# First scores behind pair 0, b_out/2 on GpSimd, and feed-forward work inside the attention loop of a one-core decoder layer

## Chip, core and metric

One core of a Trainium2 chip runs the whole layer. The metric is the device time of one execution in microseconds (us); lower is better. Before the change the median of three runs is 167.99 us.

## What is computed

A post-norm decoder layer for 16 sequences (b) of 128 tokens (t) and 128 features (d), in float32: a state-space mixer, cross attention with 16 heads of 8, and a feed-forward of 512 whose weights are ternary and whose activations are rounded to 8-bit steps.

```python
x = _layernorm(x + _L0_attn_ref(x, log_A, B_param, C_param, D_param, log_dt, ln_gamma, ln_beta, W_out, b_out))
x = _layernorm(x + _L0_xattn_ref(x, ctx, ctx, mask, W_q, W_k, W_v, W_o))
x = _layernorm(x + _L0_ffn_ref(x, w_gate, w_up, w_down))
# mixer: residual + (scan of the normalised x) @ W_out.T + b_out   (so x1 = norm(2 * x + y @ W_out.T + b_out))
# attention: softmax of scores clipped to +-50, per head, then @ W_o.T
def _act_quant(x):
    scale = 127.0 / clip(max(abs(x), axis=-1), 1e-05)
    return clip(round(x * scale), -128, 127) / scale
gate = silu(_bitlinear(x, w_gate)); up = _bitlinear(x, w_up)
return _bitlinear(gate * up, w_down)        # _bitlinear: _act_quant(x) @ ternary(w).T
```

## The kernel before

Each engine has its own instruction list, written out by hand, and semaphores tie them together. An instruction that waits holds up all that stands behind it in its engine's list. Sequences go in pairs (n = 0 to 7, two sequences bb = 0, 1 each; b = 2n + bb, also m in the feed-forward).

The front. The mixer is a convolution on TensorE (128 matmuls into PSUM tile PA). VectorE transposes its result into yT in four quarters (`turn`). x1 comes in five groups (`GROUPS`: sequences 0-1, 2-3, 4-7, 8-11, 12-15). For each, TensorE puts b_out into a PSUM bank (`out_bias`, a product of the identity `idt` with b_out) and adds yT @ W_out (`out_weights`); VectorE forms 2 * xp + that, and its mean and variance (`first_residual`); GpSimd forms the norm's factors (`norm_terms`); ScalarE normalises (`first_norm`; VectorE does the last group); TensorE transposes (`x1_turn`), ScalarE copies to x1T (`x1T_evac`), TensorE projects the queries of a pair (`project`), ScalarE copies them to QT (`query_evac`). xp, the input in the order of the convolution, is loaded by a DMA that SyncE issues behind that of Tz, and lands while the convolution runs.

The attention loop. For each sequence TensorE computes 16 score products into PA (`score`), ScalarE takes the exponential of all 2048 columns (`exp_batch`, into Tz), VectorE clips it in two halves (`clip_half`), TensorE multiplies by the values (`weigh_half`, into PB1 or PB2) and ScalarE copies out (`os_evac`). Then, a pair at a time and one or two rounds late: transposes to tokens (`to_tokens`), division (`normalise`), transposes back (`to_heads`), a copy (`ot_evac`), W_o (`out_project`), the residual with statistics (`residual`), the norm (`norm2`) and the largest magnitude of each token (`x2_max`). score(b) waits until exp_batch(b - 1) has emptied PA.

The feed-forward. `scales` turns the largest magnitudes of the first `EARLY` pairs, and later of the others, into factors; `x_scale` multiplies and rounds x into xm; `x_turn` transposes it, `xq_evac` copies it; `gate_up` makes gate and up products in PA; `silu` and `gated` form h; `h_scales` finds its scale; `h_scale` rounds it, `h_turn` and `hq_evac` transpose and copy it; `down` is the last product and, on VectorE, the last residual with statistics. GpSimd norms and SyncE stores. TensorE's loop over pairs is gate_up(2n+2), gate_up(2n+3), down(n-1), x_turn(n+2), h_turn(2n), h_turn(2n+1); VectorE's is gated, h_scales(n), down(n-1).

Of the kernel before, what the change touches and what calls it, by code (L numbers as in the profile page):

```python
# [5 lines left out]
B, T, D = 16, 128, 128  # L6
# [11 lines left out]
def program(nc, xrev, xprm, ctxT, mask, rmask, heads_w, ssm, drow, rows, wfn, out):  # L18
# [6 lines left out]
    EARLY = PAIRS - 2  # L25
# [3 lines left out]
    with ctx:  # L29
# [15 lines left out]
        neghalf = sb("neghalf", [128, B])  # L45
        ones = sb("ones", [128, 128])
# [50 lines left out]
        am, amc, sx, cg, ff, ff127 = (sb(n, [128, B]) for n in ("am", "amc", "sx", "cg", "ff", "ff127"))  # L97
        mdn = sb("mdn", [128, 1])
# [40 lines left out]
        var0, rstd0, nb0_ready, nb1_ready, xhat_ready, z_ready, u_dve, u_act, pb_zero = sems("var0 rstd0 nb0_ready nb1_ready xhat_ready z_ready u_dve u_act pb_zero")  # L139
# [13 lines left out]
        scales_ready, xm_ready, xt_done, xq_ready, gu_done, th_ready, h_ready = sems(  # L153
            "scales_ready xm_ready xt_done xq_ready gu_done th_ready h_ready")
# [47 lines left out]
        def _(pool):  # L202
# [51 lines left out]
            spread_v(1)  # L254
            for i, g5 in enumerate(GROUPS):
# [3 lines left out]
                if i == 4:  # L259
                    break  # L260
# [29 lines left out]
        def _(act):  # L290
# [726 lines left out]
```

## Time and profile before

| | us |
|---|---|
| median of 3 runs (lowest to highest) | 167.99 (167.67 to 168.63) |
| profiled execution, its own time | 169.66 |
| its span in the profile | 167.9 |
| busy in it: VectorE / TensorE / ScalarE / GpSimd | 124.4 / 117.2 / 107.5 / 65.6 |
| mean granted TensorE clock (1 is full) | 0.878 |

The span is what the rows of the trace are measured in, from its own start. No engine is busy throughout; the program goes through stages with different limits, so the shares are read stage by stage.

### The profile page before, as it was taken

The page shows a single profiled execution, that of the slowest core. Times are in us where ns is not written, and L with a number is a line of the kernel's source. Part 1 is how long each engine was busy: PE and PEld are TensorE (multiplying, and loading weights), DVE is VectorE, ACT ScalarE, POOL GpSimd, SP SyncE. Part 2 cuts the span into 40 slices and gives each one's busy share as a digit, 9 for nine tenths or more (in the row PEclk, how much of TensorE's full clock was granted, in tenths as well). Part 3 has the DMA queues.
Part 4 walks back from the last instruction along what each step waited for, and adds up shares of the span by engine and source line. Part 5 has one row for each costly group of instructions (what it writes and reads, how often), then busy time and mean ns, then how long its engine had stood idle before and what let it go on. Part 6 is the DMA issues. An engine that isn't in the chain of part 4 may idle for free.

```text
span 167.9 us, 4831 instructions
## 1 busy us (share of the span) xinstructions
PE 117.2 (70%) x1908; PEld 85.8 (51%) x1908; DVE 124.4 (74%) x375; ACT 107.5 (64%) x191; POOL 65.6 (39%) x103
## 2 busy tenths in 40 slices
PE   0026975998583888899999989867249866665540
PEld 0025654995451676676877767734027443334430
DVE  6699999825936334559889798796687999999831
ACT  3596399600466556587777856826758989997420
POOL 8389992001663001024344264042110555555552
PEclk9999998589879569999999999999855999998555
DMA  4880589300000000000000000000000000010000
GB/s 82 263 318 19 147 266 425 125 4 0 0 0 4 0 0 4 4 2 4 4 2 4 4 4 0 4 0 0 4 0 2 2 31 31 31 35 31 31 31 31
DMA packets 3583, 8.18 MB, mean 49 GB/s; under 512 B 645, under 2 KB 1798, under 8 KB 3434
## 3 DMA queue, kind: packets, MB, share of 16 engines
q1 hardware_dynamic: 3386, 7.07, 12.3%
q10 hardware_dynamic: 176, 0.82, 1.5%
q8 instruction: 15, 0.25, 0.5%
q14 instruction: 6, 0.05, 0.1%
HBM read 6.75 MB, written 1.13 MB: 47 GB/s over the span
## 4 chain that ended last, share of the span: by engine, by line
DVE 36%; PE 34%; ACT 18%; issue 4%; POOL 3%; DMA 2%; SPq 1%; DVEq 0%; POOLq 0%
PE PA L740 15%; PE PB L740 13%; ACT Tz L363 7%; DVE st L484 6%; DVE sm L683 5%; DVE U L675 5%; DVE U L696 3%; ACT x L304 2%; PE PB L943 2%; DMA cbd<-drow 2%; ACT U L324 2%; DVE mv L487 2%; DVE U L613 2%; DVE Tz L595 2%; ACT KM L314 1%
## 5 line engine op out<-in xcount | busy, mean ns | idle before, releaser
L363 ACT ACTIVATE Tz<-PA 128x2048 f32<-128x2048 f32 x16 | 30.1, 1879 | 15.6 <-PE PA L740 15.6
L595 DVE TENSOR_SCALAR Tz<-Tz 128x1024 f32<-128x1024 f32 x32 | 21.6, 698 | 12.1 <-ACT Tz L363 12.1
L740 PE MATMUL PA<-QT,KM 32*128 32x128 f32 x512 | 20.5, 300 | 3.6 <-ACT Tz L363 3.6
L740 PEld LDWEIGHTS PA<-QT,KM 32*128 32x128 f32 x512 | 17.4, 202 | 7.6 <-issue 7.6
L943 PE MATMUL PB<-Ws,U 128*128 128x128 f32 x64 | 12.0, 334 | 11.3 <-ACT U L434 11.2
L740 PE MATMUL PB<-Tz,vx 128*32 128x128 f32 x512 | 18.0, 281 | 1.2 <-DVE Tz L595 1.2
L249 POOL COPY vx<-Vc 128x128 f32<-128x128 f32 x16 | 8.6, 537 | 23.2 <-PE PB L740 22.5
L943 PEld LDWEIGHTS PB<-Ws,U 128*128 128x128 f32 x64 | 8.5, 166 | 14.6 <-ACT U L434 14.6
L304 ACT ACTIVATE x<-x,nb,rs 128x128 f32<-128x128 f32 x20 | 8.7, 514 | 10.8 <-POOL nb L262 10.8
L740 PEld LDWEIGHTS PB<-Tz,vx 128*32 128x32 f32 x512 | 13.3, 112 | 3.9 <-DVE Tz L595 1.7
L740 PE MATMUL PB<-x1T,Ws 128*128 128x256 f32 (+1 forms) x24 | 12.4, 604 | 3.6 <-ACT Vc L317 2.5
L265 POOL TENSOR_SCALAR ve<-mv 128x2 f32<-128x2 f32 x8 | 3.4, 428 | 27.2 <-DVE mv L487 27.2
L434 ACT ACTIVATE U<-U,sm 128x512 f32<-128x512 f32 x16 | 10.7, 714 | 4.5 <-DVE sm L689 4.5
L740 PE MATMUL PA<-Wt,xqT 128*128 128x512 bf16 x32 | 10.9, 439 | 3.4 <-DVE U L613 2.5
L740 PE MATMUL PB<-X,P 65*8 65x16 f32 x256 | 3.3, 223 | 13.0 <-ACT X L299 11.4
L284 POOL TENSOR_SCALAR U<-U,mv,rs 128x128 f32<-128x128 f32 x14 | 11.3, 804 | 1.4
L231 POOL TENSOR_SCALAR ve<-mv 128x4 f32<-128x4 f32 (+1 forms) x9 | 3.1, 350 | 21.9 <-DVE mv L487 21.6
L675 DVE TENSOR_TENSOR U<-U,PA 128x512 f32<-128x512 f32 x16 | 10.1, 669 | 2.0 <-ACT U L426 2.0
L426 ACT ACTIVATE U<-PA,cg 128x512 f32<-128x512 f32 x16 | 10.3, 682 | 1.7 <-PE PA L740 1.7
L441 ACT ACTIVATE hq<-PB 128x512 bf16<-128x512 f32 x16 | 9.5, 594 | 2.0 <-PE PB L943 2.0
L277 POOL TENSOR_SCALAR ve<-mv 128x2 f32<-128x2 f32 x8 | 1.8, 227 | 21.7 <-DVE mv L487 21.7
L683 DVE TENSOR_REDUCE sm<-U 128x2 f32<-128x1024 f32 x8 | 9.8, 1219 | 0.2
(107 smaller groups left out, 268.2 us busy)
## 6 DMA issues: line engine op xcount, KB each, us to landing
Tz<-kpad SPq DMA_DIRECT2D x1, 2048.0 KB, 10.8
x<-xrev SPq DMA_DIRECT2D x4, 256.0 KB, 4.1
x1T<-ctxT SPq DMA_DIRECT2D x2, 512.0 KB, 7.7
xp<-xprm SPq DMA_DIRECT2D x1, 1024.0 KB, 12.9
out<-U SPq DMA_DIRECT2D x8, 128.0 KB, 1.9
Wf<-wfn ACTq DMA_DIRECT2D x1, 768.0 KB, 4.8
Ws<-heads_w SPq DMA_DIRECT2D x1, 384.0 KB, 6.9
rowsB<-rows SPq DMA_DIRECT2D x1, 192.0 KB, 6.4
```

The source lines that it names most:

```text
L284: ins = g.tensor_scalar(yo[:, n % 2, bb, :], s3[:, n % 2, bb, :], mv3[:, n % 2, bb, 0:1], rs3[:, n % 2, bb:bb + 1], ALU.subtract, ALU.mult)
L304: ins = a.activation(x[:, b, :], x[:, b, :], ACT.Identity, scale=rs[:, b:b + 1], bias=nb[:, b:b + 1])
L363: a.activation(Eb[:, h:h + 2, :].rearrange("p u k -> p (u k)"), PA[:, :], ACT.Exp, scale=float(DH) ** -0.5).then_inc(exped, 1)
L426: a.activation(th[:, m % 2, :], PA[:, 1024 * (m % 2):1024 * (m % 2) + 512], ACT.Silu, scale=cg[:, m:m + 1]).then_inc(th_ready, 1)
L434: a.activation(hm[:, bb, :], hp[:, n % 2, bb, :], ACT.Copy, scale=sm[:, n % 2, 3, bb:bb + 1], bias=MAGIC).then_inc(hm_ready, 1)
L441: a.activation(hq[:, (m // 2) % 2, m % 2, :, :], PB[m % 2][:, :].rearrange("p (c t) -> p c t", c=4), ACT.Copy, bias=-MAGIC).then_inc(hq_re ...
L484: k = mark(v.bn_stats(st[:, b, :], x[:, b, :]))
L595: v.tensor_scalar(Eb[:, u % 4, :], Eb[:, u % 4, :], E50, EM50, ALU.min, ALU.max).then_inc(clipped, 1)
L675: v.tensor_tensor(hp[:, n % 2, bb, :], th[:, bb, :], PA[:, o + 512:o + 1024], ALU.mult).then_inc(h_ready, 1)
L683: need(mark(v.tensor_reduce(s[:, 0, :], hp[:, n % 2, :, :], AX.X, ALU.max, apply_absolute_value=True)))
L740: return t.matmul(o, l, r, start=start, stop=stop)
L943: ins = t.transpose(PB[m % 2][:, 128 * c:128 * c + 128], hm[:, m % 2, 128 * c:128 * c + 128], idt)
```

## The change

Front: `out_bias` is gone. GpSimd halves b_out and adds it to xp (VectorE then forms 2 * (xp + b_out/2)), and its norm factors come behind these adds. Only groups 0 and 1 are normalised and transposed ahead of score(0); query projection of pair 1, and the groups 2, 3 and 4, come between the products of the loop's first two rounds. VectorE normalises the last two groups instead of one.

Junction: `EARLY` falls from 6 pairs to 5. Scales, half of x_scale(0) and x_turn(0) stand inside the last round of attention, ahead of the last exponential on ScalarE; the table of Silu is loaded by a one-column activation; gate/up products and gated products of pair 0 stand between the last attention steps.

Feed-forward: the scale of h becomes min(127 / max|h|, hcap), with hcap from a table made by `scales` (two small VectorE operations in place of five), and the scale of the down product (od) is formed by GpSimd. x_scale is divided: VectorE writes the first sequence of a pair, ScalarE the second.

```diff
-    EARLY = PAIRS - 2
+    EARLY = PAIRS - 3
-        W_BANK = [0, 1, 2, 3, 3]
+        W_BANK = [0, 1, 2, 3, 0]
...
+            pool.wait_ge(ld_xp, 16)
+            for i in range(4):
+                s = slice(4 * i, 4 * i + 4)
+                signal(g.tensor_tensor(xp[:, s, :], xp[:, s, :],
+                                       bhalf[:, :].unsqueeze(1).to_broadcast([128, 4, D]), ALU.add), xb_ready, i + 1)
...
+            def down_scale(n):
+                pool.wait_ge(hmax_ready, n + 1)
...
+                for bb in range(2):
+                    b = 2 * n + bb
+                    ins = g.tensor_scalar(od[:, n % 2, bb:bb + 1], sm[:, n % 2, 0, bb:bb + 1], cod[:, b:b + 1],
+                                          odmin[:, :], ALU.mult, ALU.max)
...
+            x_scale(0)
+            exp_batch(B - 1)
+            xq_evac(0)
...
+            def x_scale(n):
+                dve.wait_ge(scales_ready, 1 if n < EARLY else 2)
+                if n >= 2:
+                    dve.wait_ge(xt_done, n - 1)
+                v.tensor_scalar(xm[:, n % 2, 0:128], X2[:, 2 * n, :], sx[:, 2 * n:2 * n + 1], MAGIC,
+                                ALU.mult, ALU.add).then_inc(xm0_ready, 1)
...
-                need(mark(v.tensor_tensor(s[:, 1, :], s[:, 0, :], ff[:, f], ALU.mult)))
-                need(mark(v.tensor_scalar(s[:, 1, :], s[:, 1, :], QMIN, None, ALU.max)))
-                k = mark(v.reciprocal(s[:, 2, :], s[:, 1, :]))
-                mark(v.tensor_scalar(od[:, n % 2, :], s[:, 1, :], mdn[:, :], None, ALU.mult))
-                need(k)
-                v.tensor_tensor(s[:, 3, :], s[:, 2, :], ff127[:, f], ALU.mult).then_inc(sc_ready, 1)
+                need(mark(v.reciprocal(s[:, 2, :], s[:, 0, :])))
+                v.scalar_tensor_tensor(out=s[:, 3, :], in0=s[:, 2, :], scalar=127.0, in1=hcap[:, 2 * n:2 * n + 2],
+                                       op0=ALU.mult, op1=ALU.min).then_inc(sc_ready, 1)
...
             for n in range(1, PAIRS):
+                if n + 1 < PAIRS:
+                    x_scale(n + 1)
                 gated(2 * n)
                 gated(2 * n + 1)
                 h_scales(n)
                 down(n - 1)
+                if n == 1:
+                    x2_max(PAIRS - 1)
+                    scales(EARLY, PAIRS)
...
             def x_turn(n):
-                pe.wait_ge(xm_ready, n + 1)
+                pe.wait_ge(xm0_ready, n + 1)
+                pe.wait_ge(xm1_ready, n + 1)
...
-            for i in range(4):
-                out_bias(i)
...
+            for i in range(5):
+                out_weights(i)
+            x1_turn(0)
+            project(0)
+            x1_turn(1)
+            score(0)
+            project(1)
```

In the lists below, a row names the line, the operation, the tile written and the tiles read. First TensorE behind the convolution. In the list before, `Ws,yT` are products of W_out, `rowsB,Ws` is the bias, `Ws,x1` transposes of x1, `x1T,Ws` a query projection and `QT,KM` the first score:

```order
L740 MATMUL PB2<-Ws,yT 128x128 x4
L813 MATMUL PA<-Ws,x1 128x128 x2
L740 MATMUL PB3<-Ws,yT 128x128 x4
L740 MATMUL PB0<-x1T,Ws 128x256
L813 MATMUL PA<-Ws,x1 128x128 x2
L740 MATMUL PB1<-x1T,Ws 128x256
L740 MATMUL PB3<-rowsB,Ws 128x512
L740 MATMUL PB3<-Ws,yT 128x128 x4
L813 MATMUL PA<-Ws,x1 128x128 x4
L740 MATMUL PB2<-x1T,Ws 128x256
L813 MATMUL PB3<-Ws,x1 128x128 x4
L740 MATMUL PA<-QT,KM 128x128 x16
```

and now, from the first product of W_out on:

```order
L796 MATMUL PB0<-Ws,yT 128x128 x2
L796 MATMUL PB1<-Ws,yT 128x128 x2
L796 MATMUL PB2<-Ws,yT 128x128 x4
L796 MATMUL PB3<-Ws,yT 128x128 x4
L796 MATMUL PB0<-Ws,yT 128x128 x4
L863 MATMUL PA<-Ws,x1 128x128 x2
L796 MATMUL PB1<-x1T,Ws 128x256
L863 MATMUL PA<-Ws,x1 128x128 x2
L796 MATMUL PA<-QT,KM 128x128 x16
L796 MATMUL PB1<-x1T,Ws 128x256
L796 MATMUL PA<-QT,KM 128x128 x16
```

The first score moved up from behind the transposes of group 3 to behind those of group 1.

Second, ScalarE in the last round of attention. Before, `Tz<-PA` is the last exponential, `U<-X2,sx` x_scale, `xqT` its copy:

```order
L363 ACTIVATE Tz<-PA 128x2048
L370 ACTIVATE U<-PB1 128x256
L370 ACTIVATE U<-PB2 128x256
L376 ACTIVATE U<-PB0 128x256
L412 ACTIVATE U<-X2,sx 128x128 x2
L420 ACTIVATE xqT<-PB2 128x256
L412 ACTIVATE U<-X2,sx 128x128 x2
L376 ACTIVATE U<-PB0 128x256
L426 ACT_TABLE_LOAD
L426 ACTIVATE U<-PA,cg 128x512 x2
```

and now, from the copy of PB0 (ot_evac of pair 5) on:

```order
L403 ACTIVATE U<-PB0 128x256
L413 ACTIVATE U<-X2,sx 128x128
L390 ACTIVATE Tz<-PA 128x2048
L420 ACTIVATE xqT<-PB0 128x256
L458 ACT_TABLE_LOAD
L458 ACTIVATE scrap<-neghalf 128x1
L397 ACTIVATE U<-PB1 128x256
L426 ACTIVATE U<-PA,cg 128x512
L397 ACTIVATE U<-PB2 128x256
```

Half of x_scale(0) moved ahead of the last exponential, and the table load from behind the last ot_evac to right behind the exponential and xq_evac(0).

Third, VectorE in a round of the feed-forward. Before, from gated (`U<-U,PA`) over the scale of h (`sm`) to the down residual (`U<-PB3,od,X2`) and its statistics:

```order
L675 TENSOR_TENSOR U<-U,PA 128x512 x2
L683 TENSOR_REDUCE sm<-U 128x2
L684 TENSOR_TENSOR sm<-sm,ff 128x2
L685 TENSOR_SCALAR sm<-sm 128x2
L686 RECIPROCAL sm<-sm 128x2
L687 TENSOR_SCALAR od<-sm,mdn 128x2
L689 TENSOR_TENSOR sm<-sm,ff127 128x2
L696 SCALAR_TENSOR_TENSOR U<-PB3,od,X2 128x128 x2
L484 BN_STATS st3<-U 128x6 x2
L487 BN_AGGR mv3<-st3 128x2 x2
```

and now the same round, with x_scale (`U<-X2,sx`) of a later pair behind the statistics:

```order
L684 TENSOR_SCALAR U<-X2,sx 128x128
L693 TENSOR_TENSOR U<-U,PA 128x512 x2
L743 TENSOR_REDUCE sm<-U 128x2
L746 RECIPROCAL sm<-sm 128x2
L747 SCALAR_TENSOR_TENSOR sm<-sm,hcap 128x2
L756 SCALAR_TENSOR_TENSOR U<-PB3,od,X2 128x128 x2
L517 BN_STATS st3<-U 128x6 x2
L520 BN_AGGR mv3<-st3 128x2 x2
```

TensorE's list of a round is as before (gate/up, down, x_turn, h_turn twice):

```order
L796 MATMUL PA<-Wt,xqT 128x512 x4
L796 MATMUL PB3<-Wt,hq 128x128 x8
L943 MATMUL PB2<-Ws,U 128x128 x2
L1011 MATMUL PB0<-Ws,U 128x128 x4
L1011 MATMUL PB1<-Ws,U 128x128 x4
```

The x_scale that VectorE does for x_turn moved in from ScalarE's list, and stands behind the residual of the down product that precedes x_turn.

## Rows read from the trace of the kernel before

**Rows 1.** the page, part 2: granted TensorE clock in 40 slices, tenths
```profile
PEclk9999998589879569999999999999855999998555
```

**Rows 2.** timeline, front: start us, us, engine, line, operation, out<-in, count, [idle before<-releaser]
```profile
36.76 1.31 DVE L565 STREAM_TRANSPOSE yT<-PA 128x512 f32<-128x512 f32 x2 [3.58 <-PE PA L740]
...
39.96 0.42 DVE L575 SCALAR_TENSOR_TENSOR x<-xp,PB 128x256 f32<-128x256 f32 x1 [1.89 <-PE PB L740]
...
41.35 0.23 POOL L231 TENSOR_SCALAR ve<-mv 128x2 f32<-128x2 f32 x1 [14.84 <-DVE mv L487]
...
44.75 0.88 ACT L304 ACTIVATE x<-x,nb,rs 128x128 f32<-128x128 f32 x2
...
51.77 0.70 PE L740 MATMUL PB<-x1T,Ws 128*128 128x256 f32 x2 [0.69 <-ACT x1T L347]
...
55.06 1.96 PE L740 MATMUL PA<-QT,KM 32*128 32x128 f32 x32
```

**Rows 3.** timeline of SyncE's queue, issue of xp
```profile
19.55 0.51 SPq L191 DMA_DIRECT2D xp<-xprm  x1
```

**Rows 4.** the page, part 6: landing of xp, median us from issue
```profile
xp<-xprm SPq DMA_DIRECT2D x1, 1024.0 KB, 12.9
```

**Rows 5.** groups of GpSimd instructions: count | busy us, mean ns | idle before
```profile
L284 POOL TENSOR_SCALAR U<-U,mv,rs 128x128 f32<-128x128 f32 x14 | 11.3, 804 | 1.4
...
L249 POOL COPY vx<-Vc 128x128 f32<-128x128 f32 x16 | 8.6, 537 | 23.2 <-PE PB L740 22.5
```

**Rows 6.** timeline, the scores of batches 5 and 15 on TensorE
```profile
73.13 1.17 PE L740 MATMUL PA<-QT,KM 32*128 32x128 f32 x32
...
106.25 1.17 PE L740 MATMUL PA<-QT,KM 32*128 32x128 f32 x32 [0.53 <-ACT Tz L363]
```

**Rows 7.** timeline, from attention to feed-forward, VectorE and ScalarE
```profile
106.14 1.29 DVE L595 TENSOR_SCALAR Tz<-Tz 128x1024 f32<-128x1024 f32 x2 [0.20 <-ACT Tz L363]
...
107.48 1.88 ACT L363 ACTIVATE Tz<-PA 128x2048 f32<-128x2048 f32 x1 [0.82 <-PE PA L740]
...
112.46 0.14 DVE L713 TENSOR_SCALAR mdn<-mw 128x1 f32<-128x1 f32 x1
...
113.47 0.69 ACT L412 ACTIVATE U<-X,sx 128x128 f32<-128x128 f32 x2 [0.57 <-DVE sx L667]
...
116.94 1.28 ACT L426 ACT_TABLE_LOAD   x1
...
124.73 1.33 ACT L434 ACTIVATE U<-U,sm 128x512 f32<-128x512 f32 x2 [1.31 <-DVE sm L689]
```

**Rows 8.** timeline, feed-forward rounds, TensorE and VectorE
```profile
125.51 1.97 PE L943 MATMUL PB<-Ws,U 128*128 128x128 f32 x8 [2.39 <-ACT U L434]
...
129.82 0.63 PE L925 MATMUL PB<-Ws,U 128*128 128x128 f32 x2
...
134.66 0.60 DVE L696 SCALAR_TENSOR_TENSOR U<-PB,od,X 128x128 f32<-128x128 f32 x2
...
135.56 1.27 PE L943 MATMUL PB<-Ws,U 128*128 128x128 f32 x8 [1.49 <-ACT U L434]
...
137.81 0.61 PE L740 MATMUL PB<-Wt,hq 128*128 128x128 bf16 x8
...
138.26 0.39 PE L925 MATMUL PB<-Ws,U 128*128 128x128 f32 x2
...
139.25 0.61 DVE L696 SCALAR_TENSOR_TENSOR U<-PB,od,X 128x128 f32<-128x128 f32 x2
...
140.57 1.25 DVE L675 TENSOR_TENSOR U<-U,PA 128x512 f32<-128x512 f32 x2
```

**Rows 9.** stretches: length, busy us (count) of PE, PEld, DVE, ACT, POOL; clock, DMA, GB/s
```profile
120.50:130.40 9.90, 7.08 (x28) 3.98 (x26) 8.29 (x30) 6.47 (x12) 0.93 (x2) 0.50 0.01 2
131.00:151.00 20.00, 13.65 (x97) 7.67 (x94) 19.14 (x62) 18.90 (x40) 11.15 (x18) 1.00 0.08 27
152.20:153.90 1.70, 0.00 (x0) 0.00 (x0) 1.56 (x10) 1.03 (x3) 0.65 (x1) 1.00 0.10 34
```

More of the change, by code:

```diff
@@ new lines, in _ @@
+            mark(v.tensor_scalar(odmin[:, :], mdn[:, :], QMIN, None, ALU.mult))
+            scales(0, EARLY)
+            x_scale(0)
+            residual(PAIRS - 3)
+            clip_half(4 * PAIRS - 2)
+            clip_half(4 * PAIRS - 1)
+            normalise(PAIRS - 2)
+            norm2(PAIRS - 3)
+            x2_max(PAIRS - 3)
+            x_scale(1)
+            gated(0)
+            residual(PAIRS - 2)
+            gated(1)
+            normalise(PAIRS - 1)
+            norm2(PAIRS - 2)
@@ L710, in norm3 @@
                 ins.then_inc(y_ready, 2)
[L713 to L718 removed]
+            h_scales(0)
             residual(PAIRS - 1)
[L720 removed]
             x2_max(PAIRS - 2)
             norm2(PAIRS - 1)
[L723 to L725 removed]
             for n in range(1, PAIRS):
+                if n + 1 < PAIRS:
+                    x_scale(n + 1)
                 gated(2 * n)
@@ L936, in gate_up @@
                 ins.then_inc(gu_done, 1)
+            for i in range(5):
[5 more added lines that the diff above has]
+            project(1)
+            pe.wait_ge(vx_set, 4)
+            pe.wait_ge(q_ready, 2)
+            for n in range(PAIRS):
+                last = n + 1 == PAIRS
+                score(2 * n + 1)
+                if n == 1:
+                    x1_turn(4)
+                if last:
+                    x_turn(0)
+                if n >= 2:
+                    out_project(n - 2)
+                weigh_half(4 * n)
+                weigh_half(4 * n + 1)
+                if n == 0:
+                    x1_turn(2)
+                if n == 1:
+                    pe.wait_ge(x1T_ready, 5)
+                if n >= 1:
+                    to_tokens(n - 1)
+                if not last:
+                    score(2 * n + 2)
+                    if n == 0:
+                        x1_turn(3)
+                        pe.wait_ge(x1T_ready, 3)
+                        project(2)
+                    if n >= 1:
+                        to_heads(n - 1)
+                else:
+                    pe.wait_ge(exped, 2 * PAIRS)
+                    gate_up(0)
+                weigh_half(4 * n + 2)
+                weigh_half(4 * n + 3)
+                if n + 3 < PAIRS:
+                    project(n + 3)
+            gate_up(1)
+            pe.wait_ge(xq_ready, 1)
+            to_heads(PAIRS - 2)
+            out_project(PAIRS - 2)
+            to_tokens(PAIRS - 1)
+            x_turn(1)
+            to_heads(PAIRS - 1)
+            out_project(PAIRS - 1)
             def h_turn(m):
```

274 lines of the change are left out of this document (121 added, 153 removed).

## The prediction

> **What bounds the kernel now.** I read the page first, then the timeline stage by stage, since the page's shares are means over four stages with different limits. Its clock row [rows 1] is below 9 tenths in the stretches that the change touches: ahead of the attention's rounds, where they turn into the feed-forward, and at the end.
>
> Front, 36.7 to 57. After the convolution TensorE writes four bias products into PSUM ahead of the W_out products, so VectorE, which has finished two transposes at 36.76 + 1.31 = 38.07, sits idle for 1.89 us until 39.96. Then five groups of x1 go one behind the other through residual, norm, transpose and query projection, and only then comes the first score, at 55.06; it ran 1.96 us because the clock had fallen to half [rows 2]. The reader is to see that score(0) needs pair 0 alone, while it waits for all.
>
> Rounds, 57 to 106. From score(5) at 73.13 to score(15) at 106.25 there are five rounds of 6.62 us [rows 6] in which TensorE never stops. What starts these rounds earlier moves everything behind them.
>
> Feed-forward, 125 to 158. One round is 4.59 us: the down residual starts at 134.66 and again at 139.25 (the rows stand for six such rounds). VectorE is busy in 19.14 of 20.00 us there, ScalarE in 18.90, TensorE in 13.65: it works from the h transposes at 135.56 to the end of the x transposes at 138.65, 3.09 us, and then pauses 1.5 us in each round until ScalarE has the next scaled h [rows 8, 9].
>
> **The change part by part.** I work in the times of before; the profiled execution took 169.66 us, 1.76 more than its span, and the median of the runs is 167.99. I add the sum of the differences to the median.
>
> 1. Bias products gone, b_out/2 on GpSimd. VectorE's first residual can start at 38.1, not 39.96: -1.85. GpSimd must have added b_out/2 to xp by then. xp was issued at 19.55 and landed 12.9 us later, at 32.45 [rows 3, 4]; GpSimd is idle then, for 14.84 us up to 41.35 [rows 2]. The four adds (128x512 each) are not in the trace. Bounds from the nearest rows: the strided copy of 128 elements, 0.54 each, is one-input and partly contended; scaled by columns it gives 2.1, less where part of it is fixed, so I take 0.7 as the floor; the two-operation pass over 128 elements, 0.80, gives 3.2 [rows 5]. I take 1.3, nearer the plain copy, since an add is one operation: done at 32.45 + 5.3 = 37.8, ahead of the first norm (39.4), cost nothing. GpSimd's norm terms are queued behind all four adds, so at 3.2 each they would end at 45.4. The Trainium skill (GPSIMD Engine Reference, section 3.1, measured 4497 ns for an add of 2048 columns) gives by my estimate 1.1 to 1.2 us for 512; by it the sum is the same. Its section 4.1 speaks against such adds, which belong on VectorE by that rule.
>
> 2. Score(0) behind pair 0. The normalisations of group 1 started at 44.75 [rows 2]; with the 1.85 they start at 42.9 and end at 43.8. W_out products 3 and 4 now stand ahead of the first x1 transposes but end by 43.0. Then a copy of x1T, the query projection (0.70) and two more copies, each under the 0.44 of one normalisation, with hand-overs: score(0) at 45.9 [rows 2]. That is 9.2 us earlier.
>
> 3. What was passed over comes back in rounds 0 and 1. exp(0) 47.1 to 49.0 (1.88 each [rows 7]); a query copy and the four normalisations of group 2 (twice 0.88) stand ahead of exp(1): 51.05. score(2) 53.0, exp(2) 54.2 to 56.1; the copies of group 3 and of the query (1.0) hold up project(3) and with it score(3) to 57.85; exp(3) 59.05 to 60.95; the copy of group 4 (0.6) holds up the first token transposes and score(4) to 62.25; exp(4) ends at 65.3, score(5) starts at 65.55 against 73.13. So of 9.2 us 1.6 are spent, and **7.6** stay. This is at full clock; TensorE has pauses up to 1.75 us here, and each score at half clock costs 0.8 more (1.96 against 1.17 [rows 2, 6]), so 5.5 is the low end.
>
> 4. Feed-forward begun in attention. Scales for five pairs are computed behind the clips of batch 14, which end at 106.14 + 1.29 = 107.43. The old chain from mdn to the scaled x took 1.0 us (112.46 to 113.47); with two small operations more, 1.3. ScalarE's half of x_scale(0) stands ahead of exp(15), so exp(15) moves from 107.48 to 109.1 [rows 7], and x_turn(0), which stands behind score(15) on TensorE, waits as long; out_project(5) and the weighing of batch 14 are queued behind it. That is 1.65 us given away. Gained: the table load of Silu (1.28, at 116.94 on the path) now lies beside TensorE's and VectorE's work, and two gate/up products come early. On VectorE out_project(5), done at 110.3, is followed by residual(5) and the last two clips, 1.3 each [rows 7]: 112.95. Then its new list, with a round's durations: normalise 0.8, norm2 0.65, maximum 0.45, half x scale 0.3, gated 0.65, residual 1.3, gated 0.65, normalise 0.8, norm2 0.6, the reduction 1.25, the scale 0.3, together 7.75: the scale of h for pair 0 at 120.7 against 124.7 [rows 7]. That is 3.9 us earlier.
>
> 5. A new ring in the feed-forward rounds. VectorE now writes half of xm(n+2), but in its own list this stands behind down(n-1); on TensorE x_turn(n+2) stands right behind down(n-1) and ahead of h_turn(n). So TensorE must wait in every round for VectorE's down residual, statistics and x scale: 139.25 to 140.57 is 1.32, plus one 128x128 pass (0.61 / 2 = 0.3), plus hand-overs 0.1: 1.72 us. Before, ScalarE wrote it long ahead. Behind the wait are queued x_turn, eight h transposes, gate/up and the next down: from the rows 137.81 + 0.61 - 135.56 = 2.86, plus 0.3 for the x transposes; I take 3.13, as the second four h transposes no longer wait. Round: **4.85** against 4.59 (ends: 4.75 and 5.0) [rows 8]. VectorE's own list becomes shorter by 0.1 (three small operations off, 0.4; x scale on, 0.3), which is worth nothing under the ring. The two small od operations on GpSimd lie in its idle time.
>
> 6. Entry into the ring. x_scale(2) stands behind norm2 of the last pair: 124.15, so h_turn(0) starts at 124.85 against 125.51 [rows 8], and the 3.9 us are down to 0.7. TensorE has paused 3 us there, so I take half clock in round 0, as before: from the h transposes at 125.51 to the x transposes at 129.82 + 0.63 it took 4.94 us, against 3.09 at full clock (135.56 to 138.65). Down(0) ends at 129.3; VectorE adds the last maximum and three pairs' scales (1.5) to the 1.62: x_turn(3) at 132.45; a round partly at half clock: x_turn(4) at 138.9; three rounds of 4.85: x_turn(7) at 153.45; from there 3.1 to the end of down(5), 1.3 down, 1.3 gated, 1.55 scale: the last scale at 160.6 against 157.7. So stages 4 to 6 **lose 2.9**.
>
> 7. Clock. Pauses of 1.5 left it at 1.00 through 20 us, the pause of 1.70 from 152.2 was followed by 0.50 [rows 9]. The new pause is 1.72 in every round, so I expect one more round at half clock: 4.94 - 3.09, **+1.8**.
>
> Sum: -7.6 + 2.9 + 1.8 = -2.9; 167.99 - 2.9 = **165.1**.
>
> **Rivals.** (a) No further round at half clock: 163.3. For it: the pauses exceed 1.5 by little. (b) More of it: two or three rounds more, or the first scores too: 166.9 to 170. For it: the row at 152.2. (c) Slower: the adds cost 3.2 us each; then GpSimd's first norm starts at 45.4 instead of 39.4 and score(0) is 6 us later: 171. It decides from 2.5 us an add, where the gain is gone (39.4 + 2.9 - 32.45 over four). For it: the 0.80 row; against: that row does two operations with two scalars per partition. (d) The ring does not close, because xm is written in time: VectorE's list sets 4.5 us, the 2 us that pair 1's scale comes earlier remain: 167.99 - 7.6 - 2.0 - 0.6, about 158. Against: the order of both engines. (e) The change does not start the scores early, since a bank or a buffer still binds score(0) to later groups: 167.99 + 4.7 = 172.7; the listed waits name none, so this is under (c) in chance.
>
> **How the numbers follow.** Forecast 42%, (a) 16%, (b) 22%, (c) and (e) 9%, (d) 11%. A measurement can tell about 0.5%, that is 167.15 to 168.83. Faster: 40 + 16 + 11 and 8 of (b) = 0.75; same: 2 + 7 of (b) + 2 of (c) = 0.11; slower 0.14. The range reaches from 161.3 to 168.5: it leaves out (d), the late adds and the worst of (b).
>
> **What would show it.** Step 1: VectorE's first residual at 38 and GpSimd's adds over before 39.4; wrong if they are longer than 1.7. Steps 2 and 3: first score near 46, score(5) near 65.5. Step 4: exp(15) 1.6 us later behind score(15) than now, TensorE idle behind score(15). Step 5: TensorE waits 1.7 us in front of x_turn for VectorE and none in front of h_turn, rounds of 4.75 to 5.0; if rounds are 4.5, (d) holds. Step 7: the clock row of the feed-forward. The prediction fails if rounds 0 and 1 carry more waits than the three I named, or if half clock returns in most rounds.

## The result and the profile after

The changed kernel takes 159.09 us (median of four runs, 157.77 to 162.14) against 167.83 (167.02 to 168.63) for the kernel before beside it: a ratio of 0.945, 95% interval [0.935, 0.956]. Forecast were 165.1 and a range of 161.3 to 168.5, so the sign was right and the gain is three times the one forecast, 8.7 us instead of 2.9. Six more runs, taken later (e5 below), make the median of all ten 159.5; that is the number to set the experiments against. A ratio compares only the fast runs of both kernels (within 1.5% of the fastest of the same kernel); the medians given are over all runs, and over the fast runs alone they would lie 0 to 1.7 us lower. The profiled execution took 157.77 with a span of 156.0, the fastest of the ten, while the one of before lay 1.8 above its median: their spans differ by 11.9 us, of which 8 to 9 are the change.

The page's clock row of the changed kernel answers to [rows 1]:

```profile
PEclk9999999969999999999999999999598799999855
```

The low stretches at the first scores are gone, the one at the turn into the feed-forward is shorter.

Timeline of its front and of scores 5 and 15 (start us, us, engine, line, operation, out<-in, count, idle before<-releaser), against [rows 2, 6]:

```profile
31.77 5.54 POOL L265 TENSOR_TENSOR xp<-xp,bhalf 128x512 f32<-128x512 f32 x4 [5.45 <-DMA xp<-xprm]
...
35.80 1.31 DVE L598 STREAM_TRANSPOSE yT<-PA 128x512 f32<-128x512 f32 x2 [3.79 <-PE PA L796]
...
37.39 0.42 DVE L608 SCALAR_TENSOR_TENSOR x<-xp,PB 128x256 f32<-128x256 f32 x1 [0.27 <-PE PB L796]
...
38.77 0.23 POOL L236 TENSOR_SCALAR ve<-mv 128x2 f32<-128x2 f32 x1 [1.46 <-DVE mv L520]
...
44.91 1.17 PE L796 MATMUL PA<-QT,KM 32*128 32x128 f32 x32 [0.62 <-ACT x1T L374]
...
63.85 1.17 PE L796 MATMUL PA<-QT,KM 32*128 32x128 f32 x32
...
96.95 1.17 PE L796 MATMUL PA<-QT,KM 32*128 32x128 f32 x32 [0.54 <-ACT Tz L390]
```

VectorE's transposes begin at 35.80 instead of 36.76, since the convolution in front of them, which the change does not touch, ended 0.96 earlier in this execution; add that to compare. The first residual waits 0.27 us, not 1.89. GpSimd has added b_out/2 by 37.31 and then waits 1.46 us for its first norm. Score(0) is at 44.91 and ran at the full clock (1.17 us, against 1.96 [rows 2]), score(5) at 63.85.

Timeline of the turn into the feed-forward, against [rows 7]:

```profile
99.31 0.40 ACT L413 ACTIVATE U<-X,sx 128x128 f32<-128x128 f32 x1 [1.96 <-DVE sx L678]
...
99.62 1.86 ACT L390 ACTIVATE Tz<-PA 128x2048 f32<-128x2048 f32 x1
...
110.57 0.16 DVE L747 SCALAR_TENSOR_TENSOR sm<-sm,hcap 128x2 f32<-128x2 f32 x1
```

From here I carry times over to those of before by the distance of score(15), 106.25 - 96.95 = 9.30. The last exponential follows its score by 2.67 us (1.23 before), and the scale of h for pair 0 is done at 110.73, that is 120.0 in the times of before.

TensorE's x transposes (L943) and h transposes (L1011) of rounds 0, 1, 2, 4 and 5, and one round of VectorE, against [rows 8] (round n begins with the x transposes of pair n + 2; behind them stand the h transposes of pair n):

```profile
114.39 0.44 PE L943 MATMUL PB<-Ws,U 128*128 128x128 f32 x2 [1.81 <-DVE U L684]
114.67 1.04 PE L1011 MATMUL PB<-Ws,U 128*128 128x128 f32 x8
...
120.15 0.69 PE L943 MATMUL PB<-Ws,U 128*128 128x128 f32 x2 [3.01 <-DVE U L684]
120.63 1.92 PE L1011 MATMUL PB<-Ws,U 128*128 128x128 f32 x8
...
125.77 0.44 PE L943 MATMUL PB<-Ws,U 128*128 128x128 f32 x2 [1.68 <-DVE U L684]
...
134.51 0.44 PE L943 MATMUL PB<-Ws,U 128*128 128x128 f32 x2 [1.70 <-DVE U L684]
...
136.56 0.62 PE L796 MATMUL PB<-Wt,hq 128*128 128x128 bf16 x8
...
138.89 0.44 PE L943 MATMUL PB<-Ws,U 128*128 128x128 f32 x2 [1.70 <-DVE U L684]
...
137.14 0.16 DVE L747 SCALAR_TENSOR_TENSOR sm<-sm,hcap 128x2 f32<-128x2 f32 x1
137.25 0.61 DVE L756 SCALAR_TENSOR_TENSOR U<-PB,od,X 128x128 f32<-128x128 f32 x2
...
138.58 0.25 DVE L684 TENSOR_SCALAR U<-X,sx 128x128 f32<-128x128 f32 x1
138.75 1.28 DVE L693 TENSOR_TENSOR U<-U,PA 128x512 f32<-128x512 f32 x2
...
141.62 0.61 DVE L756 SCALAR_TENSOR_TENSOR U<-PB,od,X 128x128 f32<-128x128 f32 x2
```

The ring is there: TensorE waits for VectorE's half of xm in every round, 1.70 us in the later ones, 1.81 ahead of round 0 and 3.01 ahead of round 1 (round 0 also holds, on VectorE, the last maximum and the scales of the last three pairs, 1.3 us). But a round takes 4.37 us, 134.51 to 138.89, not 4.85, and no wait stands in VectorE's row of operations from 137.25 to 141.62: its own list is as long as the ring. Down ends on TensorE at 137.18, VectorE gets to its residual at 137.25. The stretches, against [rows 9]:

```profile
112.00:126.00 14.00, 7.51 (x48) 5.20 (x47) 11.48 (x40) 10.73 (x20) 6.23 (x13) 0.85 0.03 11
126.00:141.00 15.00, 9.80 (x79) 6.92 (x80) 14.45 (x39) 13.97 (x28) 11.68 (x21) 1.00 0.08 27
```

The clock (third number from the end) is 1.00 in the rounds with the pause of 1.70. It was at half, the lower of its two levels (1.2 and 2.4 GHz), at the turn and in round 1, where the eight h transposes took 1.92 us; in round 0, where they took 1.04, it was at the full one.

### The profile page after: what moved, and what is told of

Same layout as the page of the kernel before. It is cut to its first block, busy times and chain, and to the rows that moved or that the text cites. A ratio compares the mean times of both kernels' runs of the same rounds, so it can differ in the third digit from the quotient of the medians.

```text
span 156.0 us, 4835 instructions
## 1 busy us (share of the span) xinstructions
PE 104.5 (67%) x1894; PEld 79.8 (51%) x1898; DVE 124.1 (80%) x366; ACT 102.8 (66%) x180; POOL 77.5 (50%) x122
## 4 chain that ended last, share of the span: by engine, by line
PE 35%; DVE 23%; ACT 17%; issue 10%; DMA 8%; POOL 4%; ACTq 0%; DVEq 0%; POOLq 0%
PE PA L796 14%; PE PB L796 14%; ACT Tz L390 7%; DMA Tz<-kpad 7%; PE PB L1011 4%; DVE st L517 4%; DVE U L693 2%; DVE U L648 2%; DVE Tz L630 2%; ACT X L326 2%; ACT U L473 2%; PE PB L943 2%; DVE U L756 2%; DVE sm L743 2%; ACT x L331 2%
## 5 line engine op out<-in xcount | busy, mean ns | idle before, releaser
L796 PE MATMUL PA<-QT,KM 32*128 32x128 f32 x512 | 18.8, 282 | 4.0 <-ACT QT L382 1.7
L796 PEld LDWEIGHTS PA<-QT,KM 32*128 32x128 f32 x512 | 15.9, 186 | 8.0 <-issue 7.2
L277 POOL TENSOR_SCALAR ve<-mv 128x2 f32<-128x2 f32 x8 | 4.0, 497 | 28.2 <-DVE mv L520 28.2
L796 PE MATMUL PB<-Tz,vx 128*32 128x128 f32 x512 | 17.5, 276 | 0.1
L254 POOL COPY vx<-Vc 128x128 f32<-128x128 f32 x16 | 7.7, 480 | 19.1 <-PE PB L796 18.5
L331 ACT ACTIVATE x<-x,nb,rs 128x128 f32<-128x128 f32 x16 | 7.1, 528 | 10.3 <-POOL nb L274 10.3
L796 PE MATMUL PB<-x1T,Ws 128*128 128x256 f32 (+1 forms) x24 | 11.4, 561 | 3.5 <-ACT Vc L344 2.0
L943 PE MATMUL PB<-Ws,U 128*128 128x128 f32 x16 | 3.7, 314 | 13.3 <-DVE U L684 13.3
L1011 PE MATMUL PB<-Ws,U 128*128 128x128 f32 x64 | 10.3, 311 | 2.5 <-ACT U L473 2.5
L1011 PEld LDWEIGHTS PB<-Ws,U 128*128 128x128 f32 x64 | 8.6, 160 | 3.1 <-ACT U L473 3.1
L237 POOL TENSOR_TENSOR rs<-ve,neghalf 128x4 f32<-128x4 f32 (+1 forms) x9 | 9.3, 1037 | 0.8
L943 PEld LDWEIGHTS PB<-Ws,U 128*128 128x128 f32 x16 | 1.7, 148 | 15.2 <-DVE U L684 15.2
```

What stands on the lines that cost most here:

```text
L237: signal(g.tensor_tensor(rs[:, s], ve[:, s], neghalf[:, s], ALU.pow), ready, i + 1)
L331: ins = a.activation(x[:, b, :], x[:, b, :], ACT.Identity, scale=rs[:, b:b + 1], bias=nb[:, b:b + 1])
L796: return t.matmul(o, l, r, start=start, stop=stop)
L1011: ins = t.transpose(PB[m % 2][:, 128 * c:128 * c + 128], hm[:, m % 2, 128 * c:128 * c + 128], idt)
```

## Experiments

Medians are of six runs each (twelve for e2). The kernel before, beside them, had 168.0 us in the group of e1 to e4, 168.1 in that of e5 to e8, and 167.2 in that of e9 to e12, so across groups differences under 1 us tell little.

**e1, the new front alone; e2, the rest alone.** e1 keeps the functions of before from the scales on (lists of junction and feed-forward, five small operations, both halves of x scale on ScalarE):

```
-    EARLY = PAIRS - 3
+    EARLY = PAIRS - 2
...
-            x_scale(0)
-            exp_batch(B - 1)
-            xq_evac(0)
...
```

> The change's front alone: bias on GpSimd, first score behind pair 0, later x1 groups in the loop's first rounds. The junction with the feed-forward, the scales and the feed-forward rounds are those of before. Theory (the front brought most of the gain, since score(5) came 8.3 us earlier in the changed kernel's trace than in the one of before, less the 0.9 by which that execution's convolution ended sooner): 160 us, 0.947 to 0.957 of before, score(0) near 45 to 46, the stretch from score(5) to the end as before. Rival (the front brought only the 7.0 or less that is left if the clock falls in its first scores, and the feed-forward brought the rest): 161.5 us or more, 0.96 or above.

Measured: 159.62 us, ratio 0.954 [0.949, 0.959]. e2 has instead the order, banks and bias products of before in front, and the new lists behind.

> The front of before with the change's junction, scales and feed-forward rounds. Theory (VectorE's list sets a round of 4.37 us, so this part is a gain): 1 to 2.5 us under before, 165.5 to 167, ratio 0.985 to 0.995; rounds of 4.35 to 4.4. Rival (what the prediction held, the new ring and the entry to it lose 2.9 us, half clock 1.8 more): 170.7 to 172.7 us, ratio 1.017 to 1.028, rounds of 4.75 to 5.0.

Measured: 168.6 us, ratio of the comparison 0.997 [0.992, 1.002]: not the loss of the rival, and of the theory's gain at most the low end. The front alone has nearly the whole gain (159.62 against 159.5 with everything), and the other half of the change is worth between a gain of 1.3 us and a loss of 0.3. What of the front's gain is the bias and what the earlier score no run separates; in the changed kernel's trace the first residual came 1.6 us earlier and score(0) 9.2. The profiled execution of e2 (168.53 us) shows where the shorter rounds are lost again:

```profile
123.04 0.69 PE L937 MATMUL PB<-Ws,U 128*128 128x128 f32 x2 [1.81 <-DVE U L674]
123.52 1.92 PE L1005 MATMUL PB<-Ws,U 128*128 128x128 f32 x8
...
130.71 0.69 PE L937 MATMUL PB<-Ws,U 128*128 128x128 f32 x2 [3.00 <-DVE U L674]
131.19 1.91 PE L1005 MATMUL PB<-Ws,U 128*128 128x128 f32 x8
...
136.64 0.44 PE L937 MATMUL PB<-Ws,U 128*128 128x128 f32 x2 [1.68 <-DVE U L674]
...
141.02 0.44 PE L937 MATMUL PB<-Ws,U 128*128 128x128 f32 x2 [1.70 <-DVE U L674]
```

Rounds of 4.38 later, but 7.67 and 5.93 us for rounds 0 and 1, with h transposes of 1.9 us, that is at the half clock. (1.3 of round 0 are the maximum and the scales named above.)

**e3, the ring opened.** One operation moved in VectorE's list:

```
-                if n + 1 < PAIRS:
-                    x_scale(n + 1)
                 gated(2 * n)
                 gated(2 * n + 1)
                 h_scales(n)
+                if n + 2 < PAIRS:
+                    x_scale(n + 2)
                 down(n - 1)
```

(x_scale(2) stays ahead of gated(2).)

> The changed kernel with the ring opened: on VectorE the half x scale of pair n+2 stands ahead of the down residual of pair n-1 instead of behind it, one line moved, nothing added or removed. Theory (VectorE's list is as long as the ring, 4.37 us, and sets the round by itself): TensorE's wait of 1.7 us ahead of the x transposes goes and comes back in the same round as waits ahead of the h transposes or the gate/up products; rounds stay at 4.3 to 4.4 and the time within 0.5% of the changed kernel. Rival (the ring sets the round): without it rounds go to ScalarE's busy time, about 4.2, and the time is 0.5 to 1.5 us less.

Measured: 156.96 us, 0.933 [0.927, 0.940]. Both were partly wrong. Rounds stay at 4.34, as the theory had it:

```profile
131.55 0.44 PE L945 MATMUL PB<-Ws,U 128*128 128x128 f32 x2 [0.81 <-DVE U L684]
...
135.89 0.44 PE L945 MATMUL PB<-Ws,U 128*128 128x128 f32 x2 [0.80 <-DVE U L684]
...
126.78 0.37 DVE L684 TENSOR_SCALAR U<-X,sx 128x128 f32<-128x128 f32 x1
126.99 0.60 DVE L756 SCALAR_TENSOR_TENSOR U<-PB,od,X 128x128 f32<-128x128 f32 x2
```

So the ring cost nothing in these rounds, yet the median fell by 2.5 us. By elimination they come from rounds 0 and 1; the table behind e12 tests that.

**e4, the half x scale of pair 2 early too.** As e3, with x_scale(2) right behind h_scales(0), ahead of residual(7).

> As the kernel with the ring opened, and in addition the half x scale of pair 2 stands on VectorE right behind the first scale of h, ahead of the residual of the last pair, so that the x transposes of pair 2, and the h transposes of pair 0 queued behind them, need not wait for that residual, its normalisation and both statistics. Theory (VectorE's list binds from the junction on): the h transposes of pair 0 start about 2 us earlier, but the list keeps its length, so the last scale of h comes at most 0.5 us earlier and the time stays within 0.5% of the changed kernel. Rival (the entry is a wait of TensorE on the path): round 0 starts 2 us earlier and 1 to 2 us of it stay to the end, 0.7 to 1.2% less than the changed kernel.

Measured: 156.38 us, 0.931 [0.925, 0.936], the fastest median of all, 3.1 us under the changed kernel. The h transposes of pair 0 start 15.82 us behind score(15), against 17.72. Both theory and rival were short of the gain, since both left out what e3 had already brought; over e3 it is 0.6, within both intervals, so no gain of the earlier start by itself is shown.

**e5, the changed kernel again.**

> The changed kernel itself once more, beside the others of this group, so that they can be set against it on one chip. The four runs taken of it gave 157.77 to 162.14 us with granted clocks of 0.938 to 0.905. Theory (its time lies 1 to 2 us above the kernel with the ring opened because its single pause of 1.7 us in each round lets the clock fall in some executions): a median of 158 to 159.5 us, with runs of clock under 0.925 above 159.5. Rival (the four runs were a poor sample and the opened ring brings nothing): a median within 0.5% of that kernel's 156.96, 156.2 to 157.7.

Measured: 159.5 us, 0.954 [0.946, 0.962]; its first four runs were no poor sample. Its profiled execution (160.05 us, span 158.3) shows TensorE, and below VectorE, where round 0 runs at half clock:

```profile
97.07 1.17 PE L796 MATMUL PA<-QT,KM 32*128 32x128 f32 x32 [0.53 <-ACT Tz L390]
...
114.77 0.69 PE L943 MATMUL PB<-Ws,U 128*128 128x128 f32 x2 [1.81 <-DVE U L684]
115.25 1.91 PE L1011 MATMUL PB<-Ws,U 128*128 128x128 f32 x8
...
122.33 0.69 PE L943 MATMUL PB<-Ws,U 128*128 128x128 f32 x2 [3.00 <-DVE U L684]
...
128.21 0.44 PE L943 MATMUL PB<-Ws,U 128*128 128x128 f32 x2 [1.68 <-DVE U L684]
...
119.37 0.61 DVE L756 SCALAR_TENSOR_TENSOR U<-PB,od,X 128x128 f32<-128x128 f32 x2 [1.78 <-PE PB L796]
...
126.57 0.61 DVE L756 SCALAR_TENSOR_TENSOR U<-PB,od,X 128x128 f32<-128x128 f32 x2 [1.41 <-PE PB L796]
```

Here lies the price of the ring. At half clock TensorE needs 4.56 us from the x transposes of pair 2 to the end of down(0), where it took 2.67 in the later rounds at full clock; VectorE then waits for it (1.78 and 1.41 us in rounds 0 and 1), and TensorE in turn waits 3.00 for VectorE: neither covers the other. From score(15) to the x transposes of pair 4 it is 31.14 us here and 28.82 in the first profile, where only round 1 ran at half clock: 2.3 us, as much as their spans differ. The theory had the median right, but not the place: the pauses of 1.7 in the later rounds leave the clock at 1.00; it falls ahead of round 0. Nor did each run of low clock lie above 159.5 (two of 0.917 had 158.9).

**e6, five small operations on VectorE again.** Everything else as in the changed kernel, except that `scales` needs one small operation less and `odmin` is gone:

```
-                need(mark(v.reciprocal(s[:, 2, :], s[:, 0, :])))
-                v.scalar_tensor_tensor(...)
+                need(mark(v.tensor_tensor(s[:, 1, :], s[:, 0, :], ff[:, f], ALU.mult)))
+                need(mark(v.tensor_scalar(s[:, 1, :], s[:, 1, :], QMIN, None, ALU.max)))
+                k = mark(v.reciprocal(s[:, 2, :], s[:, 1, :]))
+                mark(v.tensor_scalar(od[:, n % 2, :], s[:, 1, :], mdn[:, :], None, ALU.mult))
+                need(k)
+                v.tensor_tensor(s[:, 3, :], s[:, 2, :], hcap[:, f], ALU.mult)
```

> The changed kernel with the five small operations per pair for the scale of h (among them od) on VectorE again and none of them on GpSimd. Theory (VectorE's list sets the round): three more small operations of 0.15 to 0.2 us in each of eight rounds, so rounds of 4.8 to 4.9 against 4.37 and 3 to 4 us more than the changed kernel. Rival (TensorE's wait for the half x scale sets the round, and the small operations lie in its shadow): rounds within 0.15 of 4.37 and at most 1 us more.

Measured: 163.1 us, 0.977 [0.971, 0.984], 3.6 above the changed kernel; rounds of 4.75 (VectorE's residual starts at 130.09 and 134.84). The theory holds: in these rounds VectorE's list is what counts, 0.38 us for three small operations. Not all of the 3.6 is the list: in the profile one later round, behind a pause of 2.08, also ran at half clock (h transposes of 1.91 at 142.32) and took 5.35.

**e7, x scale on ScalarE alone.** Both halves as before the change, no x_scale on VectorE.

> The changed kernel with both halves of every x scale on ScalarE, as before the change; VectorE's list is shorter by one operation of 0.28 us per pair, ScalarE's longer by one of 0.3 to 0.39. The ring does not exist then. Theory (both lists are nearly equally long, VectorE's 4.37, ScalarE's 4.2): ScalarE now sets the round, 4.5 to 4.6, and the time is 0.5 to 2 us above the changed kernel. Rival (the ring costs more than the half x scale saves): rounds of 4.2 or less and 1 us under the changed kernel.

Measured: 157.04 us, 0.938 [0.930, 0.946], 2.5 under the changed kernel. The theory was wrong in size and sign: ScalarE does set the round, but at 4.29 (131.10 to 135.39), since the second of two like operations in a row adds only 0.3 (0.68 for both, 0.39 for one):

```profile
131.10 0.68 ACT L414 ACTIVATE U<-X,sx 128x128 f32<-128x128 f32 x2
...
135.39 0.68 ACT L414 ACTIVATE U<-X,sx 128x128 f32<-128x128 f32 x2
```

Over eight rounds 0.08 each are 0.6 us; the other 1.9, by subtraction, come from rounds 0 and 1, where no ring is left. That part of the change, half of the x scale to VectorE, was a loss by itself in the median; the table behind e12 shows in which executions.

**e8, the last exponential first.** On e4: exp_batch(15) ahead of x_scale(0) on ScalarE, x_turn(0) right ahead of gate_up(0) on TensorE.

> The kernel with the ring opened and the half x scale of pair 2 early, and in addition the last exponential stands ahead of the first x scale on ScalarE again, and the x transposes of pair 0 on TensorE right ahead of its gate/up products instead of behind the last score. Theory (the 1.45 us by which the last exponential was held up lie on the path, since VectorE waits 1.1 us for the out-projection behind it): the exponential follows its score at 1.2 us instead of 2.7, and the time is 0.7 to 1.4 us less, about 155.3. Rival (VectorE's list from the junction on is the path and its waits there are made up later): within 0.5 us of 156.4.

Measured: 156.64 us, 0.933 [0.923, 0.943]: no gain on e4. The exponential did follow its score by 1.23 us (99.42 behind 98.19), and the h transposes of pair 0 started 15.45 us behind the score, 0.37 earlier than in e4; the last scale of h comes 0.6 earlier, counted from score(15). So of the 1.45 us given away there at most 0.6 is left, and in the times, across two groups, nothing is seen of it.

**e9, only pairs 2 and 3 early.** x_scale(2) as in e4, x_scale(3) ahead of down(0); from pair 4 on as in the changed kernel.

> The changed kernel with VectorE's half x scale of pairs 2 and 3 alone moved ahead (pair 2 right behind the first scale of h, pair 3 ahead of the first down residual); from pair 4 on it stays behind the down residual, so the ring stands in the rounds from the third on. Theory (at full clock the ring is no longer than VectorE's list, and it binds only in the first two rounds, where the clock is at half): rounds of 4.37 with TensorE's wait of 1.7 from the third on, and the time of the kernel with everything moved, 156.4, within 1 us; 2.5 to 3 us under the changed kernel. Rival (the later rounds' ring costs as well): 158 to 159.5 us.

Measured: 158.32 us, 0.943 [0.934, 0.951], between the two. Inconclusive in the time: three runs have 156.36 to 157.75, as the theory had it, three 158.88 to 161.05. The profiled execution (159.27) shows that the ring had moved by one round, into a stretch still partly at half clock (0.50 from 124 to 126): 120.57 to 128.20 for round 1, 7.63 us, of which 1.3 are the maximum and the scales.

**e10, TensorE's pauses filled.** On the changed kernel, transposes of the unit matrix whose output nobody reads:

```
+            def fill(k, bank):
+                for _ in range(k):
+                    t.transpose(PB[bank][:, 0:128], idt, idt)
...
             out_project(PAIRS - 2)
+            fill(4, 0)
             to_tokens(PAIRS - 1)
             x_turn(1)
+            fill(6, 0)
             to_heads(PAIRS - 1)
+            fill(2, 1)
             out_project(PAIRS - 1)
...
                 if n + 2 < PAIRS:
+                    fill(8, 2)
                     x_turn(n + 2)
```

> The changed kernel with idle transposes on TensorE in its pauses, into banks that no other engine reads there: four, six and two around the last token and head transposes, eight ahead of each x transpose from pair 2 on. They add no work to the result. Theory (the pauses at the turn into the feed-forward and ahead of the x transposes let the clock fall in the first two rounds, and half clock there makes the ring longer than VectorE's list): the clock stays at 1.00 through rounds 0 and 1 and the time is 2 to 3 us under the changed kernel, 156.5 to 157.5. Rival (the clock falls there for another reason, or the ring costs its waits at full clock too): rounds 0 and 1 still at 5.7 and more, and no gain, or up to 1 us lost where the eight stand at half clock in front of the x transposes.

Measured: 157.39 us (155.99 to 158.19), ratio 0.945 [0.938, 0.951] in its group. All six executions had a clock of 0.937 or more; of the ten of the changed kernel three had. So the fill raised the clock. The time lies 1 to 2 us under the changed kernel's, but across two groups, and the intervals of the ratios (0.945 [0.938, 0.951] and 0.954 [0.946, 0.962]) overlap: that work which does nothing saves time is likely, not shown. In the profile round 1 runs at the full clock:

```profile
114.59 1.91 PE L1018 MATMUL PB<-Ws,U 128*128 128x128 f32 x8
...
118.42 1.04 PE L958 MATMUL PB<-Ws 128*128 128x128 f32 x8
121.58 0.44 PE L943 MATMUL PB<-Ws,U 128*128 128x128 f32 x2 [2.12 <-DVE U L684]
121.86 1.04 PE L1018 MATMUL PB<-Ws,U 128*128 128x128 f32 x8
...
125.95 0.44 PE L943 MATMUL PB<-Ws,U 128*128 128x128 f32 x2 [0.81 <-DVE U L684]
```

Round 1 takes 4.37 with the ring in place (5.62 and 5.88 in the two profiles of the changed kernel). Round 0 stayed at half clock, against the theory, so the fill ahead of it was not enough or not in the right place; that stays open.

**e11, the adds on GpSimd doubled.** A quarter of b_out, added twice.

> The changed kernel with a quarter of b_out added twice on GpSimd, so eight adds of 1.38 us instead of four; the result is the same. Theory (GpSimd is free until the first norm terms at 38.8 and the four adds end 1.5 us ahead of that, so they are covered and cost nothing; eight end at about 42.8): the first score 4 us later, and 3.5 to 4.5 us more than the changed kernel, 163 to 164. Rival (GpSimd's terms have more slack, or later x1 groups make up for a late first one): less than 2 us more.

Measured: 165.58 us, 0.990 [0.981, 0.999]: 6.1 us more than the changed kernel, more than the theory gave.

```profile
41.31 1.27 POOL L267 TENSOR_TENSOR xp<-xp,bhalf 128x512 f32<-128x512 f32 x1
42.66 0.23 POOL L236 TENSOR_SCALAR ve<-mv 128x2 f32<-128x2 f32 x1
...
49.52 2.09 PE L798 MATMUL PA<-QT,KM 32*128 32x128 f32 x32 [0.56 <-ACT x1T L376]
...
71.05 1.17 PE L798 MATMUL PA<-QT,KM 32*128 32x128 f32 x32
```

The first norm terms come at 42.66 instead of 38.77, with no wait ahead of them, and score(0) at 49.52 instead of 44.91. That is 4.6 us later, and 5.5 if one counts that this execution's convolution ended 0.88 earlier (VectorE's transposes at 34.92). The first two scores then run at half clock, and score(5) is 7.2 us later; but this execution (168.48 us) is one of the two longest of six, and the other four took 164.2 to 166.4. The cover of the four adds is real, and it is 1.46 us thick.

**e12, e4 with the fill.**

> The kernel with the ring opened and the half x scale of pair 2 early, with the same idle transposes on TensorE, four instead of eight ahead of each x transpose. Theory (with the ring open VectorE's list binds from the junction on at either clock, so a full clock in rounds 0 and 1 is worth little): within 1 us of 156.4. Rival (half clock costs in these rounds by itself): 1.5 us or more under 156.4.

Measured: 156.63 us, 0.940 [0.932, 0.947]. The theory holds: the clock is 1.00 through rounds 0 and 1 in its profile, and without the ring that is worth nothing that can be seen. Below are the stretch of e12 and, over the 12 us from the h transposes of pair 0 on, those of e4 and e5:

```profile
111.00:123.00 12.00, 8.36 (x58) 5.05 (x59) 10.68 (x36) 9.14 (x18) 5.17 (x10) 1.00 0.01 3
...
112.07:124.07 12.00, 9.30 (x48) 5.48 (x48) 10.16 (x32) 9.03 (x18) 5.67 (x11) 0.72 0.04 12
...
115.25:127.25 12.00, 8.28 (x43) 5.86 (x42) 8.43 (x28) 7.90 (x15) 4.15 (x8) 0.71 0.04 12
```

The profiles can be compared without the front, from the start of score(15) to the start of the last scale of h, with the clock in those 12 us:

| kernel, profiled execution | clock | us |
|---|---|---|
| before | 0.80 | 51.28 |
| e1, front alone | 0.87 | 50.64 |
| changed, first profile | 0.86 | 48.74 |
| changed, e5 | 0.71 | 51.07 |
| e3, ring opened | 0.86 | 48.49 |
| e7, x scale on ScalarE | 0.86 | 48.87 |
| e10, changed with fill | 0.86 | 48.79 |
| e4, ring opened, pair 2 early | 0.72 | 48.04 |
| e12, e4 with fill | 1.00 | 48.29 |

At 0.72 and 0.71 e4 and e5 differ by 3.0 us, for the opened ring and the early x scale of pair 2 together: VectorE waits 0.43 and 0.33 us for the down products of rounds 0 and 1 in e4, 1.78 and 1.41 in e5. At 0.86, with one of the two rounds at half clock, the changed kernel, e3, e7 and e10 lie within 0.4 of each other. So in these profiles the ring has its price where both rounds run at half clock, and the second half of the change is worth 1.9 us against e1 or nothing, by the clock that an execution gets. One thing stays open: with the ring opened, too, executions with a lower clock over the whole span are longer (e4: 155.31 us at 0.959, 158.56 at 0.913). None of the long ones was profiled, so where they lose it is not known.

## Why the prediction was wrong, step by step

**Step 1, bias and adds: right.** First residual at 37.39 + 0.96 = 38.35 (38.1 forecast). The adds took 1.33 each on average (1.3 taken) and were over 1.46 us before they were needed. The Trainium skill's figure (GPSIMD Engine Reference, section 3.1) had given 1.1 to 1.2 by my estimate; the measured 1.26 to 1.42 is a little more. The Trainium skill's rule that adds belong on VectorE (same page, section 4.1) was not tried, as no run put them there; on GpSimd, which had nothing else to do, they cost nothing. By e11 most of the gain is gone at about twice the length, as rival (c) put it at 2.5 us an add: at two adds of 1.3 the ratio is 0.990.

**Step 2, score(0): right.** 44.91 + 0.96 = 45.9, as forecast.

**Step 3: right in kind, 0.7 to 0.8 short in size.** Score(5) at 63.85 + 0.96 = 64.8, not 65.55; so 8.3 us earlier, not 7.6, and 8.4 in the time of e1. The hold-ups in rounds 0 and 1 cost a little less each than I added up: scores 2 to 5 came 0.3, 0.55, 0.7 and 0.75 sooner than worked out.

**Step 4: right.** The exponential was held up by 1.45 us (1.65 forecast), the scale of h came at 120.0 (120.7 forecast). By e8 those 1.45 us cost at most 0.6 in the end.

**Step 5, the ring: the mechanism was there, its size was wrong.** The term was 1.72 + 3.13 = 4.85 a round. The first part was exact (1.70). For TensorE's part I took 2.86 from a round of before and added 0.3; but in those 2.86 stood, as I read the rows, waits for ScalarE inside the h transposes (1.27 for eight [rows 8], against 1.04 now) and behind them. Now TensorE takes 2.67, x transposes and all. 1.70 + 2.67 = 4.37, just VectorE's own list, which was 4.59 before and which I had put at 4.5. So the ring closes and costs nothing at full clock; e3 and e6 show that the list binds. Three rounds between pairs 4 and 7 were 1.4 us too long in the sum.

**Step 6, the entry: the half clock was right, the durations too long.** In e5, with the same half clock, the x transposes of pairs 3 and 4 stand at 122.33 + 9.18 = 131.5 and 137.4 (9.18 is that execution's distance of score(15)), where I had 132.45 and 138.9. In the first profile round 0 was at the full clock and they came at 129.45 and 135.1. That the half clock would make the ring longer than the list, and cost VectorE 1.78 and 1.41 us of its own time, I had in the sum without seeing that it is the ring's only price. (The last terms of that step add up to 160.7, not 160.6.)

**Step 7, the clock: wrong.** I added 1.8 for one more round at half clock because the new pause of 1.72 was as long as the one followed by 0.50 in [rows 9]. [rows 9] show that pause itself at 1.00; the 3.1 us behind it have 0.56 in the trace. The pauses of 1.70 left the clock at 1.00 through 15 us, while in the same execution the stretch behind a wait of 1.39, at 146.6, ran at 0.53: the length of one pause does not tell what the clock does. Two rounds at half clock there are, in e5's profile (clock 0.918; seven of the ten runs have 0.905 to 0.919), but they are those of step 6, already counted.

Altogether steps 4 to 7 were to lose 4.7 us. Measured they are worth little either way: 159.5 against e1's 159.62, and 0.997 [0.992, 1.002] alone. The forecast was 5.6 us too high, and the steps account for it: 0.7 in step 3, 1.8 in step 7, and 3.1 in steps 5 and 6, where e5's last scale of h is done at 148.30 + 9.18 = 157.5 and not at 160.6. So what failed is the price of the ring: a round of 4.85 where 4.37 was measured, an entry that was too long, and a round at half clock counted on top. Rival (a), no further round at half clock, had its condition met, but kept the ring's price and gave 163.3. The rival that came nearest was (d), 158, whose condition (no ring) was not met, though its round of 4.5 was the closer one; its number was near by luck. The range failed because every price of the ring was taken from the slow side, and (d) was left out of it. One reading in the prediction that nothing hangs on was also wrong: TensorE does stop in the attention's rounds, 0.53 us ahead of score(15) in [rows 6].

## What to carry to other kernels

In this kernel a wait that the change put into a loop cost only what the closed chain through it exceeded the longest engine list; time such a chain from operations that do not themselves contain waits, and once at each clock. Where two engines wait for each other in turn, a slow clock on one is not hidden by the other: with the small operation that closes the chain moved (here 0.28 us, ahead of the residual, and for pair 2 behind the first scale of h), the same low clock of 0.72 left 0.8 us of VectorE's waits in rounds 0 and 1 instead of 3.2. Split a change that has parts in different stages, and time each alone: here one half held nearly the whole gain, and in the other a saving of 3.6 us (e6) stood beside a loss of 2.5 (e7).

## What the runs showed of the hardware

GpSimd's adds and VectorE's pass over the FFN weights (1536 columns) hold each other up, which the prediction had not priced. In e1 the adds had started first, and the pass took 2.02 us instead of 0.96; in e11 both started at 30.95, the pass kept 0.96 and the first add took 2.17 against 1.26 to 1.32 for those after it:

```profile
31.13 2.02 DVE L572 TENSOR_SCALAR Wf<-Wf 128x1536 f32<-128x1536 f32 x1
...
30.62 6.42 POOL L265 TENSOR_TENSOR xp<-xp,bhalf 128x512 f32<-128x512 f32 x4 [4.59 <-DMA xp<-xprm]
```

The Trainium skill (SBUF — State Buffer, section "SBUF: two separate sides") says that these two engines share a pair of ports under an exclusive lock, held for the whole instruction by whoever starts first, if VectorE's operation is in a two-port mode or reads two inputs from SBUF. The traces agree with the order of starting; in which mode the pass ran, no run here shows. It cost nothing here, as VectorE then waits another 1.95 us for the convolution. And idle transposes of a constant in TensorE's pauses raised the mean clock to 0.937 or more in all six runs (e10), where seven of ten had 0.919 or less without them; the median was 1 to 2 us lower, which the noise between the groups does not quite let one call shown.
